# Keys and values of a second cross attention projected inside an earlier loop and kept in DRAM

### What is the reference?

```python
x = layernorm(x + state_scan(x))              # 512 channels x 16 states, 100 steps
x = layernorm(x + cross_attention_0(x, ctx))  # 4 heads
x = layernorm(x + experts(x))
x = layernorm(x + causal_attention(x))
x = layernorm(x + cross_attention_1(x, ctx))  # 16 heads, below
x = layernorm(x + fp4_mlp(x))

# state_scan, for each channel d and state n:
A_d = exp(A * delta); B_d = (A_d - 1) / A * Bm        # (a special case for tiny A)
h = A_d * h + B_d * xs;  y = sum_n(h * C)

# cross_attention_1:
q = (x @ Wq + bq); k = (ctx @ Wk + bk); v = (ctx @ Wv + bv)   # 16 heads of 32
attn = softmax(q @ k^T / sqrt(32)); out = attn @ v
h = relu(out @ W1 + b1) @ W2 + b2
```

### What was edited?

The 112 groups of key and value products move into the state loop: twelve ahead of it, the others spread over its 64 rounds, through PSUM banks 4 to 7. ScalarE reads each bank into one of four staging buffers, and a DMA stores it to DRAM. The loop is unrolled and its order turned: all 16 states of a chunk, then the next chunk, so that a chunk's sums need two banks and start afresh, and the residual is added chunk by chunk. A state's two rows are then fetched in every round (64 loads of two rows broadcast to all partitions, four buffers) where 16 states were fetched once each. The context is loaded a first time for the products and again for the first cross attention. In the second cross attention a batch's keys and values come from DRAM into two sets of buffers; scores are made head by head with the transposes between them; ScalarE copies the third group of transposes out of a bank of its own; the bias of the values is added to the normalised output.

```diff
@@ state loop, TensorE
+            def kv_group(g):
+
+                b, i, bank = g // NKV, g % NKV, 4 + g % 4
+                if i == 0:
+                    pe.wait_ge(s_ct[b % 2], 16 * (b // 2 + 1))
+                if g >= 4:
+                    pe.wait_ge(kv_ev, g - 3)
+                if i < 2 * KD:
+                    m, half = i // 2, i % 2
+                    for c in range(KC):
+                        done = pe.matmul(PS[:, bank, 0:SH], xkw[:, c, m * P:(m + 1) * P],
+                                         CT[b % 2][:, c, half * SH:(half + 1) * SH], start=(c == 0), stop=(c == KC - 1))
+                else:
+                    j = i - 2 * KD
+                    for c in range(KC):
+                        done = pe.matmul(PS[0:width(j), bank, :], CT[b % 2][:, c, j * P:j * P + width(j)], xvw[:, c, :],
+                                         start=(c == 0), stop=(c == KC - 1))
+                done.then_inc(kv_full, 1)
+            for g in range(AHEAD):
+                kv_group(g)
             pe.wait_ge(proj_ev, 10)
-            for b in range(8):
-                pe.matmul(PS[:, b, 0:HALF], ident[:, :], ZERO, start=True, stop=False)
             pe.sem_inc(v_used, 2)
...
+            for r in range(ROUNDS):
+                c, n = r // N, r % N
+                for g in groups_of(r, product_round):
+                    kv_group(g)
+                pe.wait_ge(v_ready, r + 1)
+                for h in range(2):
+                    last = pe.matmul(PS[:, 2 * (c % 2) + h, 0:HALF], ident[:, :], V[:, r % 2, h * HALF:(h + 1) * HALF],
+                                     start=(n == 0), stop=(n == N - 1))
+                last.then_inc(v_used, 1)
@@ state loop, SyncE
+            for r in range(4):
+                load_rows(r)
+            for g in range(8):
+                store_group(g)
+            for r in range(ROUNDS + 1):
+                if r + 4 < ROUNDS:
+                    sp.wait_ge(v_ready, r + 1)
+                    load_rows(r + 4)
+                for g in groups_of(r, read_round):
+                    store_group(g)
...
+            sp.wait_ge(kv_full, B * NKV)
+            for e in range(2):
+                load_ctxT(e, e)
+                load_ctx(e, e)
@@ state loop, ScalarE
+            for r in range(ROUNDS + 1):
+                if r < ROUNDS:
+                    c, n = r // N, r % N
+                    act.wait_ge(ad_free, r + 1)
+                    act.activation(AD[:, r % 2, :], DL[:, c, :], ACT.Exp, scale=AA[:, c, n:n + 1]).then_inc(ad_ready, 1)
+                for g in groups_of(r, read_round):
+                    kv_read(g)
@@ second cross attention, TensorE
-            for g in range(NKV):
-                kv_group(0, 0, g, g % 8, first=True)
...
             def xattn_tensor(b, prev, nxt, e):
                 for p in range(NP):
+                    owner, last_pair, side = (prev, NP - 1, 1 - e) if p == 0 else (b, p - 1, e)
                     if b is not None:
                         if p == 0:
                             pe.wait_ge(qbx, b + 1)
-                        scores_pair(b, p, e)
+                            pe.wait_ge(s_cx[e], b * 24 + (48 - 24 * e))
+                        scores(b, 2 * p, e)
...
-                    groups = GROUPS[p] if nxt is not None else []
-                    if groups:
-                        kv_group(nxt, 1 - e, groups[0], 7)
-                    owner, last_pair, side = (prev, NP - 1, 1 - e) if p == 0 else (b, p - 1, e)
-                    if owner is not None:
-                        for i in range(3):
-                            if i == 2 and len(groups) > 1:
-                                kv_group(nxt, 1 - e, groups[1], 7)
-                            transpose_group(owner, last_pair, i)
+                    if owner is not None:
+                        transpose_group(owner, last_pair, 0)
+                    if b is not None:
+                        scores(b, 2 * p + 1, e)
+                    if owner is not None:
+                        transpose_group(owner, last_pair, 1)
+                        if p == 1 and prev is not None:
+                            sums_spread(prev)
                             pe.wait_ge(otx_free, prev * 2 + 2)
+                        transpose_group(owner, last_pair, 2)
```

More of the change, by code:

```diff
@@ L45 @@
 VEC = {}
-for _name, _n in (("delta_b", KD), ("dt_bias", KD), ("sel_b", KD), ("bo", KD), ("bq", KD), ("bk", KD),
+for _name, _n in (("delta_b", KD), ("dt_bias", KD), ("sel_b", KD), ("bo", KD), ("bq", KD), ("bk", KD), ("bv", KD),
                   ("b1", FM), ("b2", KD)):
@@ L154, in program @@
         SP1, SP2, SP3 = at(6400, KD, T), at(9600, KD, T), at(12800, KD, T)
-        BC = at(6400, 2, 2, T)
-        AD = at(9600, 2, T)
-        U, W, HS, V = at(11200, 2, T), at(12800, 2, T), at(14400, 2, T), at(16000, 2, T)
+        BC = [at(6400 + 2 * T * j, 2, T) for j in range(4)]
+        AD, U, W, HS = (at(12800 + 2 * T * j, 2, T) for j in range(4))
+        V = at(39232, 2, T)
         dw = at(17600, KD, D)
@@ L192, in program, with product_round, read_round, groups_of @@
         s_out = sem("out_stored")
-        zero_ready, flag_read = sem("zero_ready"), sem("tiny_flag_read")
+        zero_ready = sem("zero_ready")
+        NKV, ROUNDS, AHEAD = 2 * KD + SJ, N * KD, 12
+        def product_round(g):
+            return (g - AHEAD) * ROUNDS // (B * NKV - AHEAD)
+        def read_round(g):
+            return (g - 8) // 2 if g < AHEAD else product_round(g) + 1
+        def groups_of(r, when):
+            return [g for g in range(8 if when is read_round else AHEAD, B * NKV) if when(g) == r]
         def sp_step(m):
@@ L353, in program @@
         HX = at(0, 2 * KD, T)
-        s_wx, s_wm, s_cx = sem("xattn1_weights_loaded"), sem("xattn1_mlp_loaded"), [sem(f"ctx1_loaded_{e}") for e in range(2)]
-        kv_full, k_read, v_read = sem("kv_bank_full"), sem("keys_read"), sem("values_read")
+        s_wx, s_wm, s_cx = sem("xattn1_weights_loaded"), sem("xattn1_mlp_loaded"), [sem(f"kv_loaded_{e}") for e in range(2)]
+        ptx_act = sem("xprobs_read_act")
         qx_read, qbx = sem("qx_read"), sem("qx_copied")
@@ L463, in _, with load_rows, store_group @@
             sp.wait_ge(sp_dve, 3 * KD + 2)
[L464 to L474, removed]
+            bc_rows = bc_dram.rearrange("(w n) t -> n w t", w=2)
+            def load_rows(r):
+                n = r % N
+                sp.dma_start(BC[r % 4], bc_rows[n:n + 1, :, :].to_broadcast([P, 2, T])).then_inc(s_bc[r % 4], 16)
+            def store_group(g):
+                b, i = g // NKV, g % NKV
+                sp.wait_ge(kv_ev, g + 1)
+                if i < 2 * KD:
+                    first = i // 2 * S + i % 2 * SH
+                    sp.dma_start(kx_dram[b, :, first:first + SH], STG[g % 4][:, 0:SH]).then_inc(s_kv[g % 4], 16)
+                else:
+                    j = i - 2 * KD
+                    sp.dma_start(vx_dram[b, 0:width(j), j * D:(j + 1) * D], STG[g % 4][0:width(j), :]).then_inc(s_kv[g % 4], 16)
+            for r in range(4):
[8 more added lines that the diff above has]
+                    store_group(g)
+                for b in range(2, B):
+                    if product_round((b - 1) * NKV - 1) + 1 == r:
+                        sp.wait_ge(kv_full, (b - 1) * NKV)
+                        load_ctxT(b, b % 2)
+            sp.wait_ge(kv_full, B * NKV)
+            for e in range(2):
+                load_ctxT(e, e)
+                load_ctx(e, e)
             sp.wait_ge(zero_ready, 1)
@@ L530, in _, with load_kv @@
             sp.dma_start(causal, mask_d).then_inc(s_wd2, 16)
[L531 to L535, removed]
+            def load_kv(b, e):
+                whole = (SJ - 1) * D
+                sp.dma_start(KX[e].rearrange("p m s -> p (m s)"), kx_dram[bass.ds(b, 1), :, :].rearrange("a p w -> (a p) w")).then_inc(s_cx[e], 16)
+                sp.dma_start(VX[e][:, 0:SJ - 1, :].rearrange("p j d -> p (j d)"),
+                             vx_dram[bass.ds(b, 1), :, 0:whole].rearrange("a p w -> (a p) w")).then_inc(s_cx[e], 16)
+                sp.dma_start(VX[e][0:width(SJ - 1), SJ - 1, :],
+                             vx_dram[bass.ds(b, 1), 0:width(SJ - 1), whole:whole + D].rearrange("a p w -> (a p) w")).then_inc(s_cx[e], 16)
             sp.dma_start(xqw, xq1.rearrange("(k p) o -> p k o", p=P)).then_inc(s_wx, 16)
-            sp.dma_start(bvr, bv1.to_broadcast([P, D])).then_inc(s_wx, 16)
             sp.wait_ge(v1_full, B)
             sp.dma_start(HEADS, heads.rearrange("h (c m) -> h c m", c=KD)).then_inc(s_wx, 16)
-            load_cx(0, 0)
-            load_cx(1, 1)
             sp.wait_ge(o_full, 2 * KD + 2 * KD)
+            for j in range(4):
+                sp.wait_ge(s_kv[j], 16 * (B * NKV // 4))
             sp.dma_start(w1x, xw1.rearrange("(k p) o -> p k o", p=P)).then_inc(s_wm, 16)
             sp.dma_start(w2x, xw2.rearrange("(k p) o -> p k o", p=P)).then_inc(s_wm, 16)
[L546 to L549, removed]
```

(187 more changed lines are left out.)

145 lines of the change are left out of this document (56 added, 89 removed).

### What does the profiler show before the change?

The page is one execution under the profiler, slowest core; times in us unless marked ns, Lnnn a source line. Parts: engine busy times, 40 slices in busy tenths (PEclk is TensorE's granted clock), DMA queues, the critical chain, the costliest instruction groups (busy, mean ns, idle before and its releaser), DMA issues.

```text
span 2546.5 us, 27438 instructions
## 1 busy us (share of the span) xinstructions
PE 2126.5 (84%) x9809; PEld 1346.0 (53%) x9809; DVE 1558.0 (61%) x2116; ACT 794.3 (31%) x1212; POOL 90.0 (4%) x140
## 2 busy tenths in 40 slices
PE   5355558999997999999998898988787988978997
PEld 3112224566657877777774674555454555544443
DVE  3899997867664589999733643444444444036664
ACT  2221112211213478888621321222222222111221
POOL 0000000110000200000110000000000000000000
PEclk9576769999998999999999769999899995989998
DMA  5111131332230589999630102000000000200000
GB/s 187 52 39 39 51 108 38 105 119 84 86 141 3 208 339 356 366 351 363 261 114 0 36 1 84 1 19 18 19 18 19 1 1 1 102 34 3 6 8 10
DMA packets 66480, 241.37 MB, mean 95 GB/s; under 512 B 9416, under 2 KB 20412, under 8 KB 49884
## 3 DMA queue, kind: packets, MB, share of 16 engines
q1 hardware_dynamic: 58044, 216.31, 23.2%
q0 software_dynamic: 8352, 23.87, 2.9%
HBM read 215.99 MB, written 24.15 MB: 94 GB/s over the span
## 4 chain that ended last, share of the span: by engine, by line
PE 64%; DVE 16%; issue 13%; ACT 5%; DMA 1%; POOL 1%; DVEq 0%; SPq 0%; ACTq 0%; POOLq 0%
PE PS L1006 5%; PE PS L749 5%; PE PS L881 5%; PE PS L906 4%; PE PS L669 4%; PE PS L658 4%; PE PS L876 3%; PE PS L772 3%; PE PS L1023 3%; PE PS L753 2%; DVE ARENA L1474 2%; DVE ARENA L1484 2%; PE PS L803 2%; PE PS L978 2%; PE PS L925 2%
## 5 line engine op out<-in xcount | busy, mean ns | idle before, releaser
L1647 DVE TENSOR_TENSOR SPLIT<-REST,SPLIT 128x1024 fp32r<-128x1024 f32 x244 | 295.1, 1223 | 34.3 <-ACT SPLIT L1132 21.8
L612 PE MATMUL PS<-ARENA,ident 128*128 128x400 f32 x256 | 161.4, 774 | 162.6 <-DVE ARENA L1474 162.1
L1132 ACT ACTIVATE SPLIT<-REST 128x1024 fp32r<-128x1024 f32 x244 | 256.1, 1059 | 62.5 <-PE PS L776 39.0
L1254 ACT ACTIVATE SQ<-PS,ARENA 100x722 f32<-100x722 f32 x128 | 109.2, 858 | 347.1 <-DVE ARENA L1848 347.1
L612 PEld LDWEIGHTS PS<-ARENA,ident 128*128 128x128 f32 x256 | 62.6, 270 | 261.5 <-DVE ARENA L1474 228.3
L1848 DVE TENSOR_REDUCE ARENA<-PS 100x1 f32<-100x722 f32 x128 | 110.4, 904 | 137.3 <-PE PS L906 137.3
L876 PE MATMUL PS<-ARENA 128*128 128x361 f32 x384 | 147.0, 526 | 33.1 <-ACT ARENA L1247 16.2
L749 PE MATMUL PS<-SPLIT 128*128 128x512 f32 x640 | 172.4, 391 | 1.5 <-issue 1.5
L881 PE MATMUL PS<-ARENA 128*128 128x512 f32 (+1 forms) x288 | 134.7, 606 | 5.3 <-ACT ARENA L1237 4.0
L1006 PE MATMUL PS<-ARENA 128*128 128x512 f32 (+1 forms) x336 | 138.0, 572 | 0.7 <-ACT ARENA L1310 0.7
L1080 ACT ACTIVATE ARENA<-ARENA 128x800 f32<-128x800 f32 x64 | 61.5, 962 | 246.9 <-DVE ARENA L1470 236.0
(11 more groups left out here) (288 smaller groups left out, 3550.1 us busy)
## 6 DMA issues: line engine op xcount, KB each, us to landing
REST<-in_wcr SPq DMA_DIRECT2D x120, 1024.0 KB, 5.6
ARENA<-in_ctxT SPq DMA_DIRECT2D x16, 1083.0 KB, 7.7
ARENA<-bc_rows SPq DMA_DIRECT2D x32, 400.0 KB, 4.1
ARENA<-in_wf POOLq DMA_DIRECT2D x33, 256.0 KB, 3.2
quantised_weights<-ARENA POOLq DMA_DIRECT2D x33, 256.0 KB, 2.3
ARENA<-quantised_weights SPq DMA_DIRECT2D x3, 2816.0 KB, 15.4
ARENA<-in_ctxN SPq DMA_DIRECT2D x8, 960.0 KB
REST<-in_wcs SPq DMA_DIRECT2D x6, 1024.0 KB, 7.0
```

The source lines that it names most:

```text
L612: last = pe.matmul(PS[:, 2 * c + h, 0:HALF], ident[:, :], V[:, c % 2, h * HALF:(h + 1) * HALF], start=False, stop=False)
L1132: act.activation(CHW[c % 4].rearrange("p j o -> p (j o)"), CR[slot][:, c % 2 * CW:(c % 2 + 1) * CW], ACT.Copy).then_inc(ck_high, 1)
L1647: v.tensor_tensor(CLW[c % 4].rearrange("p j o -> p (j o)"), CR[slot][:, c % 2 * CW:(c % 2 + 1) * CW], CHW[c % 4].rearrange("p j o -> p (j ...
```

### How fast was the old version?

| | |
|---|---|
| median of 3 runs | 2547.78 us (2541.91 to 2550.44) |
| profiled execution, its own time | 2548.12 us |
| its span | 2546.5 us |
| TensorE busy (matmul) | 2126.5 us, 84% |
| VectorE busy | 1558.0 us, 61% |
| ScalarE busy | 794.3 us, 31% |
| mean granted clock of TensorE | 0.899 |
| HBM read, written | 215.99 MB, 24.15 MB |

### What was expected?

VectorE was taken to bound the state loop until TensorE passed it, and TensorE the second cross attention. Attention with first batch, loop, and banks with residual: 2548 - 263 + 45 - 8 = 2322 us, 8 times in 10 between 2270 and 2390.

### Faster or slower?

Slower: a run takes 3.7% more time than it did.

The changed kernel takes 2642.16 us (median of 4 runs, 2635.5 to 2644.22) against 2545.29 us before: 1.0374 times as long, 95% interval 1.0346 to 1.0402. Its profiled execution took 2635.5 us, with a span of 2633.9 us; the mean granted clock fell from 0.899 to 0.838. Where the text gives a clock, 1.0 is full speed.

The account below looks back on a forecast made before the run.

Parts of the forecast that it names:

- The second cross attention: Second cross attention: 548 us becomes 320, 228 saved; with the first batch 263.
- the waits, forecast at 98: Second cross attention: 78 us in which TensorE idled before, plus 20 because a head's chain loses products that filled its waits.
- TensorE keeps 222 us (469 - 247): Second cross attention: of 469 us TensorE work, 247 us of key and value products leave; mostly scores and transposes stay.
- Splitting the pairs: Second cross attention: splitting pairs, with a third of the copies on ScalarE, shortens a head's chain; no separate size given.
- The loop: State loop: 100 product groups add 251 us, TensorE needs up to 362 and passes VectorE as bound; 345 us, +45.
- the transfers fit: State loop: 85 MB at about 311 GB/s at full share takes 273 us, fitting with little room; the main risk.
- its three parts one after another (651 us): State loop, if two buffers are too few: 111 + 251 + 289 = 651 us, kernel near 2628 us; slower given 0.03.
- Ahead of the loop: Before the state loop: twelve product groups run while TensorE waits for the softplus; no cost added to the sum.
- The first batch's products and the loop's tail: Ahead of the second cross attention: 35 us of products leave; fresh banks and chunkwise residual give back about 8.

### Why was the prediction wrong?

The prediction was 2322 us, 226 us faster; measured were 2642.16 us, 97 us slower than before.

**The cause.** The second cross attention was forecast at 320 us and took 605. TensorE's own work there, forecast at 222 us, took 571; the waits, forecast at 98, were 34. Two things made the difference, and for each a run put it back. The key and value products were the dense work of the stretch, 128 rows by 128 weight columns: without them the granted clock of the attention went from 0.91 to 0.50, the lower of its two levels, 1.2 GHz. And the new head-by-head order took away that the 32-row scores of two heads run side by side. With the scores of a pair put back together alone, the kernel took 2515.98 us, 0.988 of the time before (0.9856 to 0.9904), TensorE's work in the attention fell from 571 to 393 us, and the clock stayed at 0.50. With four dense products added in front of each pair as well, the clock rose to 0.84 and the same work took about 219 us, near the 222 of the forecast. So about 178 us of TensorE's time hang on the order and about 174 on the clock, taken in that sequence. The order decides the sign: put back alone, it turns the loss of 97 us into a gain of 32 us. That the gain is 32 and not 226 us I put mostly to the clock, by those 174 us. It is an inference: the added products cost more than they gave back (2652.58 us), so no run shows the attention at a high clock in less time.

**The step that failed.** "TensorE keeps 222 us (469 - 247)", out of which the attention was put at 320 us: TensorE kept 571. The sum left out two things: that the clock could fall, and that the new order of the scores could cost TensorE time (see the pairs below). As to the clock, the subtraction took durations from rows at a clock of 0.91 and carried them into a stretch from which the work that had gone with that clock was taken away. The trace of before held a warning: in the state loop, where TensorE waited for VectorE, the clock stood at 0.69. But the clock did not simply follow TensorE's busy share. In the attention after the change TensorE shows records for 571 of 605 us, 94%, more than before (469 of 548, 86%), and runs at 0.50; one added product per head, of 32 rows and 100 weight columns, raised the busy share to 96% and left the clock at 0.50 (2798.6 us), where as many of 128 rows and 128 columns brought it to 0.60. With four such dense products per pair the share was lower, 467 of 612 us, 76%, and the clock 0.84.

The Trainium skill's page "TensorE: Matmul & The Clock Gate" says (What's actually happening) that the throttled state is the default and that activity releases it, and advises (Why this matters for your kernels) to keep TensorE busy without long idle gaps between its bursts. By that advice taken alone the clock would have held here. The trace of the changed kernel disagrees: between 1650 and 2235 us the longest wait of a TensorE group on another engine is 1.0 us, and the clock was 0.50.

**Splitting the pairs.** The prediction said that splitting the pairs shortens a head's chain, as a gain. At the clock of 0.50 it cost 128 us of the attention (605 us, against 477 with the pairs put back). Four score records of one head take 2.72 us; eight records of two heads, on different rows, take 2.73 us. The Trainium skill's page "TensorE: Matmul & The Clock Gate" (Why this matters for your kernels) says that products of fewer than 128 rows run concurrently when each lies in another group of 32 rows. The traces agree: the two heads of a pair lie in neighbouring groups, and twice the records took the same time.

**The loop.** Forecast +45 us, because TensorE would pass VectorE as the bound; measured +50 between the first and the last state sum. The size was right, the reason only in part. TensorE is busy 313 of 351 us, at 0.96, and the state sums fell from 161.4 to 105.7 us, as scaled (about 111). But neither TensorE nor VectorE, with 292 us, fills the loop: VectorE waited 50.9 us for decays, which ScalarE makes in order behind its reads of the key and value banks, and those reads wait for the products and, for 90 us in all, for stores that have not emptied one of the four staging buffers. In the chain of work that ended the loop last, stores are 34%; from issue to landing a key store took 6.2 us in the median. By their bytes the transfers fit, as forecast (219 GB/s at a share of 0.77); the time until a store lands was not in the forecast. No run with more staging buffers shows what it costs. That the loop would run its three parts one after another (651 us) did not happen.

**Ahead of the loop.** Forecast as free, measured +20 us. SyncE holds the first row loads until VectorE has done the last step but one of the softplus, at 75.9 us, and the key stores come after them in SyncE's program; the first was issued at 78.4 us and took 10.8 us. So ScalarE stood 18.7 us before a full staging buffer, with the first decays behind it. No run had the stores ahead of the loads.

**The first batch's products and the loop's tail.** Forecast -43, measured -38 between the last state sum and the first score.

Together: 285 of the 320 us by which the forecast missed lie in the attention, about 20 at the loop's start, about 10 in the other two terms; the rest is that the profiled execution, from which the stretches are read, lies about 7 us below the median.

Not tried: the old kernel with only the products taken out of its attention. The run with the pairs together has the old order of scores without the products and comes close to it, but keeps the new copies by ScalarE and the loads of keys and values.

### What carries over to other kernels?

When dense products leave a stretch, the work that stays may no longer run at the clock at which its rows were measured: work out the stretch at both levels of the granted clock, and read the clock of every stretch, not only the mean of the span. Here a busy share of 94% went with the low level. Before splitting pairs of narrow products into single ones, look whether their records overlap in the timeline: here the eight of a pair took no longer than the four of one head. And where a small set of buffers waits for stores, count the time until a store lands, not only its bytes: here, by the trace, that was 34% of the loop's chain.

### What did the runs show of the hardware?

TensorE can be busy for 94 to 96% of a stretch and be granted 0.50, with 32-row scores, 100-row transposes and products of 32 weight columns. Adding products of 128 rows and 128 weight columns in between gave 0.60 (one per head), 0.67, 0.84 and 0.81 (two, four and six per pair of heads). One product of 32 rows and 100 columns per head left it at 0.50. Eight 32-row score records of two heads took 2.73 us at that clock, four of one head 2.72 us.
